# The stage behind the attention loop of a gated graph layer: first layers with rows on partitions, statistics by bn_stats, a new unit order, and the last tile strip by strip

## What was changed

The last of the 64 tiles is taken strip by strip, with the row of x sums behind the second strip. Behind the loop the first layer of a unit has rows on partitions: one bank per 128 rows x 512 features. VectorE adds the bias (loaded as rows), takes bn_stats and bn_aggr; GpSimd takes 1/std; ScalarE applies scale and offset; TensorE transposes the result in eight blocks of 128 x 128 per unit, and Silu reads that from PSUM. The centring of weights and bias is gone, as are `variance`, `std_row` and the squares. The last four units in the order are now enhanced, enhanced, gate, gate; the lists of all engines are in new orders and finer pieces. Four slots replace six. GpSimd keeps the eight additions to the own rows and the 1/std.

```diff
+BIAS_AT = 91520
 # attend: the loop
-        for t in range(TILES):
-            begin, final = t == 0, t == TILES - 1
+        for t in range(TILES - 1):
...
+        t = TILES - 1
+        for name in ("x_column", "g_hi", "g_lo", "w_hi", "w_lo"):
+            pe.wait_ge(sem[name], FK if name == "x_column" else TILES)
+        for s in range(STRIPS):
+            high, low = w_hi[:, t % WS, s * P:(s + 1) * P], w_lo[:, t % WS, s * P:(s + 1) * P]
+            nc.tensor.matmul(ps[:, s, 0:FE], high, g_hi[:, t % GR], start=False, stop=False)
+            nc.tensor.matmul(ps[:, s, 0:FE], high, g_lo[:, t % GR], start=False, stop=False)
+            nc.tensor.matmul(ps[:, s, 0:FE], low, g_hi[:, t % GR], start=False, stop=True).then_inc(sem["strip"], 1)
+            if s == FK - 1:
+                for k in range(FK):
+                    last = nc.tensor.matmul(ps[:, k, COLS - P:COLS], xpart[...].broadcast_to([P, P]), keep["ident"][:, :], start=True, stop=True)
+                last.then_inc(sem["x_row"], 1)
...
-        def late_mean(t):
...
+            if c == CHUNKS - 1:
+                sp.wait_ge(sem["x_slice"], SLICES)
+                for b, n in enumerate(("g1_b", "fe1_b")):
+                    sp.dma_start(bias[:, b], d[n].partition_broadcast(P)).then_inc(sem["in_bias"], 16)
 # after: the stage behind it
-    ENHANCED, GATE = (0, 1, 6, 7), (2, 3, 4, 5)
-    UNITS, SLOTS, TWO = 2 * QUARTERS, 6, 2
+    ENHANCED, GATE = (0, 1, 4, 5), (2, 3, 6, 7)
+    UNITS, SLOTS, TWO, LAST = 2 * QUARTERS, 4, 2, QUARTERS - 1
...
-        def first_layer(u):
-        def variance(u):
-        def std_row(u):
-        def second_layer(u):
...
+        def first(u, s):
...
+            out = bank(pe, ("first", u, s), "y", u * QS + s + 1)
...
+            for i, (k, part_hi, part_lo) in enumerate(parts):
+                if is_gate(u) and i == FK:
+                    pe.wait_ge(sem["ha_lo"], q + 1)
+                nc.tensor.matmul(out, part_hi, hi[n][:, k], start=(i == 0), stop=False)
+                nc.tensor.matmul(out, part_hi, lo[n][:, k], start=False, stop=False)
+                last = nc.tensor.matmul(out, part_lo, hi[n][:, k], start=False, stop=(i == len(parts) - 1))
+            last.then_inc(sem["first_mm"], 1)
+
+        def flip(u, s, pairs):
+            pe.wait_ge(sem["yn"], u * QS + s + 1)
+            for i in pairs:
+                out = halves(bank(pe, ("flip", u, i), "v", u * GK + 2 * i + 2) if s == 0 else made("flip", u, i))
+                for b in range(2):
+                    m = 2 * i + b
+                    last = nc.tensor.transpose(out[:, b, s * P:(s + 1) * P], y[:, u % SLOTS, s, m * P:(m + 1) * P], ident[:, :])
...
+        second(6, 0, (2, 3)), second(6, 1), second(7, 0, (0, 1)), second(7, 0, (2, 3)), back(2, 0), back(2, 1), second(7, 1), back(3, 0), back(3, 1)
 # ScalarE
-            nc.scalar.activation(sq[:, u % SLOTS, 2:4], y[:, u % SLOTS, 2:4], ACT.Square).then_inc(sem["sq"], 1)
+        def normalise(u, s):
+            act.wait_ge(sem["off"], u + 1)
+            nc.scalar.activation(y[...], y[...], ACT.Identity, bias=off[:, u, s:s + 1], scale=rs[:, u, s:s + 1]).then_inc(sem["yn"], 1)
+        def silu(u, m):
...
+            nc.scalar.activation(v[...], halves(made("flip", u, m // 2))[:, m % 2], ACT.Silu, bias=column(shift, m), scale=column(scale, m)).then_inc(sem["v"], 1)
...
+        nc.scalar.activation(keep["loc"][:, 0:1], keep["loc"][:, 0:1], ACT.Silu)
 # VectorE
-        def normalise(u):
+        def biased(u, s):
...
+            nc.vector.tensor_tensor(y[:, u % SLOTS, s], made("first", u, s), bias[:, 0 if is_gate(u) else 1], ALU.add).then_inc(sem["y"], 1)
+        def stats(u, s):
+            dve.wait_ge(sem["y"], u * QS + s + 1)
+            nc.vector.bn_stats(y_bn[:, u, s], y[:, u % SLOTS, s]).then_inc(sem["y_bn"], 1)
...
+        fused_stats(3, 1), moments(0, 3), fused_scaled(3, 0), fused_scaled(3, 1), shift(2), residual(3, 0), residual(3, 1), residual_stats(3, 0)
+        residual_stats(3, 1), moments(1, 3), last_norm(0), last_norm(1)
 # GpSimd: gone are
-        def square_sum(u):
-        def v_low_last(u):
-        def fuse_gated(q):
```

More of the change, by code:

```diff
@@ L162, in build @@
         ps = ctx.enter_context(nc.psum_tensor("ps", [P, BANKS, COLS], F32))
-        first, second = Arena(nc, ctx, "first", 93 * 1024), Arena(nc, ctx, "second", 69 * 1024)
+        first, second = Arena(nc, ctx, "first", BIAS_AT + 8 * G1), Arena(nc, ctx, "second", 69 * 1024)
         parts = [part(nc, d, keep, ps, sem, first, second) for part in (before, attend, after)]
@@ L770, in late_high @@
             second_free(act)
[L771 to L777, removed]
-        def late_mean(t):
[L781 to L789, removed]
+            high, _, values = late_part(i)
+            act.wait_ge(sem["in_late"], 16 * len(LATE))
+            nc.scalar.copy(high, values).then_inc(sem["late_hi"], 1)
         def x_slice(t):
@@ L960, in after, with bank @@
     ha_hi, ha_lo = last_part("ha_hi", [P, TWO, FK, QC], F32R), last_part("ha_lo", [P, TWO, FK, QC], F32R)
[L961 to L964, removed]
+    y = last_part("y", [P, SLOTS, QS, G1])
+    v_lo, v = first.overlaid("v", [P, SLOTS, GK, QC])
+    v_hi = last_part("v_hi", [P, SLOTS, GK, QC], F32R)
+    y_bn, y_mv = last_part("y_bn", [P, UNITS, QS, 6]), last_part("y_mv", [P, UNITS, QS, 2])
+    rs, off = last_part("rs", [P, UNITS, QS]), last_part("off", [P, UNITS, QS])
     tg = last_part("tg", [P, QUARTERS, FK, QC])
     bn, mv, sd, nm = last_part("bn", [P, 2, STRIPS, 6]), last_part("mv", [P, 2, STRIPS, 2]), last_part("sd", [P, 2, STRIPS]), last_part("nm", [P, STRIPS])
[L969 to L981, removed]
+    assert first.at <= BIAS_AT
+    bias = keep["bias"]
+    bank_of, bank_freed, taken = {}, {s: ("num", s + 1) for s in range(STRIPS)}, [0]
+    def bank(pe, job, name, count):
+        n = bank_of[job] = taken[0] % BANKS
+        taken[0] += 1
         reader, times = bank_freed[n]
@@ L1011, in gpsimd, with own_row @@
     def gpsimd(pool):
[L1012 to L1015, removed]
-        def square_sum(u):
[L1019 to L1024, removed]
+        def own_row(s):
+            nc.gpsimd.tensor_tensor(keep["x_own"][:, s], keep["x_own"][:, s], keep["ln_b"][:, :], ALU.add).then_inc(sem["xb"], 1)
         def inverse_std(u):
-            pool.wait_ge(sem["var"], u + 1)
-            nc.gpsimd.tensor_tensor(rs[:, u], var[:, u], keep["minus_half"][:, 0:QS], ALU.pow).then_inc(sem["rs"], 1)
+            pool.wait_ge(sem["y_var"], u + 1)
+            nc.gpsimd.tensor_tensor(rs[:, u], rs[:, u], keep["minus_half"][:, 0:QS], ALU.pow).then_inc(sem["rs"], 1)
         def row_std(i, q):
@@ L1085, in first_layer @@
             if is_gate(u):
-                pe.wait_ge(sem["ha_lo"], q + 1)
-                n, K, part_hi, part_lo = "g1_w", GK, gate_in(ha_hi, keep["hs_hi"]), gate_in(ha_lo, keep["hs_lo"])
-            else:
-                n, K, part_hi, part_lo = "fe1_w", FK, lambda k: keep["wh_hi"][:, g, k, at:at + QC], lambda k: keep["wh_lo"][:, g, k, at:at + QC]
-            for i in range(GK // 2):
-                out = bank(pe, f"first{u}", i, "y", u * GK + 2 * i + 2)
+                n, parts = "g1_w", [(FK + k, keep["hs_hi"][:, k, own], keep["hs_lo"][:, k, own]) for k in range(FK)]
@@ new lines, in first @@
+                parts += [(k, ha_hi[:, q % TWO, k, rows], ha_lo[:, q % TWO, k, rows]) for k in range(FK)]
+            else:
+                n, parts = "fe1_w", [(k, keep["wh_hi"][:, g, k, at:at + P], keep["wh_lo"][:, g, k, at:at + P]) for k in range(FK)]
+            for i, (k, part_hi, part_lo) in enumerate(parts):
[4 more added lines that the diff above has]
+                last = nc.tensor.matmul(out, part_lo, hi[n][:, k], start=False, stop=(i == len(parts) - 1))
@@ L1097, in variance @@
-        def variance(u):
-            pe.wait_ge(sem["sq_sum"], u + 1)
-            out = bank(pe, f"var{u}", 0, "var", u + 1)
-            for s in range(QS):
-                for b in range(2):
-                    last = nc.tensor.matmul(out[:, 0, s:s + 1], sq[:, u % SLOTS, b, s * P:(s + 1) * P], in512, start=(b == 0), stop=(b == 1))
-            last.then_inc(sem["var_mm"], 1)
-        def std_row(u):
-            pe.wait_ge(sem["rs"], u + 1)
-            out = bank(pe, f"std{u}", 0, "t", (u + 1) * 2)
-            for s in range(QS):
-                last = nc.tensor.matmul(out[:, 0, s * P:(s + 1) * P], rs[:, u, s:s + 1].broadcast_to([P, P]), ident[:, :], start=True, stop=True)
-            last.then_inc(sem["rs_mm"], 1)
@@ L1112, in second_layer @@
-        def second_layer(u):
-            def parts(k):
-                if u < UNITS - 1:
-                    pe.wait_ge(sem["v_lo"], u * 2 + k // 2 + 1)
-                else:
-                    pe.wait_ge(sem["v_lo_last"], k // 2 + 1)
-            n = "g2_w" if is_gate(u) else "fe2_w"
-            reader, count = ("tg" if is_gate(u) else "he", (quarter(u) + 1) * FK)
-            out = bank(pe, f"second{u}", 0, reader, count)
```

(155 more changed lines are left out.)

221 lines of the change are left out of this document (104 added, 117 removed).

## The program it belongs to

```python
# h = x [8192, 256]; adj [8192, 8192] int32, sparse with a full diagonal; _ln = layer norm with gain and bias
Wh = h @ W
e = Wh @ a_src + (Wh @ a_dst).T
e = where(e > 0, e, 0.2 * e); e = where(adj > 0, e, -9e15)
h_attn = softmax(e, axis=1) @ Wh
h_enh = silu(_ln(Wh @ fe1_w + fe1_b, fe_ln_g, fe_ln_b)) @ fe2_w + fe2_b        # 256 -> 512 -> 256
hs = ...                                                    # a state branch, row by row of Wh, [8192, 256]
comb = concatenate([h_attn, hs], axis=1)                                        # 512 wide
g = sigmoid(silu(_ln(comb @ g1_w + g1_b, g_ln_g, g_ln_b)) @ g2_w + g2_b)        # 512 -> 512 -> 256
fused = g * h_attn + (1.0 - g) * hs + h_enh
out = _layernorm(x + _ln(fused, ln_g, ln_b))
```

## Baseline

| what | us |
|---|---|
| three runs | 380.38 (median), 377.06, 391.36 |
| profiled execution, span of its slowest core (0) | 378.2 |
| spans of the eight cores in it | 369.7 to 378.2 |
| loop's last product (line 746) ends | 277.3 |
| TensorE busy over the span | 335.2 (89%) |
| VectorE busy | 296.5 (78%) |
| ScalarE busy | 219.6 (58%) |
| GpSimd busy | 47.7 (13%) |
| last instruction that the chain of waits shows | 375.1 (VectorE, line 1314), then the last store |

### One profiled run, no edit

The page is one execution under the profiler, slowest core; times in us unless marked ns, Lnnn a source line. Parts: engine busy times, 40 slices in busy tenths (PEclk is TensorE's granted clock), DMA queues, the critical chain, the costliest instruction groups (busy, mean ns, idle before and its releaser), DMA issues.

```text
span 378.2 us, 6669 instructions; the slowest of 8 cores (369.7 to 378.2 us)
## 1 busy us (share of the span) xinstructions
PE 335.2 (89%) x2419; PEld 309.0 (82%) x2419; DVE 296.5 (78%) x531; ACT 219.6 (58%) x378; POOL 47.7 (13%) x57
## 2 busy tenths in 40 slices
PE   0939999979999999997999998999988999999830
PEld 0626575649999999997999898999988999999720
DVE  1356899769999999886999999999844245349996
ACT  3554372544645556846877775774356682597611
POOL 0100000000000000015000000000014114347642
PEclk9979999998999999998999999999999999999875
DMA  6895469807989999579999988970000000000002
GB/s 121 240 280 220 169 221 278 323 0 243 291 257 322 330 304 319 220 219 299 340 356 331 320 259 285 300 270 0 4 2 3 2 0 2 2 0 3 0 29 83
DMA packets 24485, 68.52 MB, mean 181 GB/s; under 512 B 2304, under 2 KB 15488, under 8 KB 19328
## 3 DMA queue, kind: packets, MB, share of 16 engines
q1 hardware_dynamic: 24448, 68.06, 55.5%
HBM read 67.00 MB, written 1.05 MB: 180 GB/s over the span
## 4 chain that ended last, share of the span: by engine, by line
PE 66%; DVE 15%; DMA 6%; issue 6%; SPq 2%; ACT 2%; POOL 2%; POOLq 0%; DVEq 0%; ACTq 0%
PE ps L746 14%; PE ps L743 12%; PE ps L742 11%; PE ps L128 7%; PE ps L129 6%; PE ps L130 6%; DVE ring_w_lo L844 4%; DVE ring_m L838 4%; PE ps L385 4%; DMA tiny<-D 3%; DMA ring_xt_slot<-xt_slices 3%; PE ps L331 2%; PE ps L1102 1%; DVE gate_num L1301 1%; DVE gate_bn L1278 1%
## 5 line engine op out<-in xcount | busy, mean ns | idle before, releaser
L742 PE MATMUL ps<-ring_g_hi,ring_w_hi 128*128 128x258 f32 x512 | 127.8, 286 | 2.6 <-ACT ring_w_hi L763 2.6
L743 PE MATMUL ps<-ring_g_lo,ring_w_hi 128*128 128x258 f32 x512 | 127.0, 285 | 0.0
L742 PEld LDWEIGHTS ps<-ring_g_hi,ring_w_hi 128*128 128x128 f32 x512 | 98.3, 192 | 3.0 <-issue 3.0
L743 PEld LDWEIGHTS ps<-ring_g_lo,ring_w_hi 128*128 128x128 f32 x512 | 98.6, 193 | 0.2 <-issue 0.2
L763 ACT ACTIVATE ring_w_hi<-ring_m 128x1024 fp32r<-128x1024 f32 x64 | 67.5, 1055 | 36.1 <-DVE ring_m L838 36.0
L838 DVE SCALAR_TENSOR_TENSOR ring_m<-he,q_all,ring_adj 128x1024 f32<-128x1024 f32 x64 | 82.5, 1289 | 1.9 <-ACT he L475 1.9
L844 DVE SCALAR_TENSOR_TENSOR ring_w_lo<-ring_m,ring_w_hi 128x1024 fp32r<-128x1024 f32 x64 | 78.9, 1232 | 6.0 <-ACT ring_w_hi L763 6.0
L746 PE MATMUL ps<-ring_g_hi,ring_w_lo 128*128 128x258 f32 x512 | 73.6, 287 | 4.7 <-DVE ring_w_lo L844 4.6
L746 PEld LDWEIGHTS ps<-ring_g_hi,ring_w_lo 128*128 128x128 f32 x512 | 66.7, 191 | 6.3 <-DVE ring_w_lo L844 6.3
L757 ACT ACTIVATE ring_g_hi<-ring_x_in,f_all 128x258 fp32r<-128x258 f32 x64 | 32.1, 503 | 26.1 <-PE ps L746 21.0
L851 DVE SCALAR_TENSOR_TENSOR ring_g_lo<-ring_x_in,f_all,ring_g_hi 128x258 fp32r<-128x258 f32 x64 | 31.9, 498 | 1.1 <-ACT ring_g_hi L757 1.1
(11 more groups left out here) (200 smaller groups left out, 595.2 us busy)
## 6 DMA issues: line engine op xcount, KB each, us to landing
ring_adj<-adj_chunks SPq DMA_DIRECT2D x32, 1024.0 KB, 8.2
early_x_sb<-x_chunks SPq DMA_DIRECT2D x8, 1024.0 KB, 11.6
ring_x_in<-x_chunks SPq DMA_DIRECT2D x32, 256.0 KB, 8.7
ring_xt_slot<-xt_slices SPq DMA_DIRECT2D x16, 512.0 KB, 9.2
early_xt_raw<-xt_own SPq DMA_DIRECT2D x4, 256.0 KB, 7.5
long_W_hz_raw<-W_hz SPq DMA_DIRECT2D x1, 1024.0 KB, 11.3
late_g_w_raw<-g_w SPq DMA_DIRECT2D x1, 1024.0 KB, 8.9
late_fe_w_raw<-fe_w SPq DMA_DIRECT2D x2, 512.0 KB, 16.2
```

The lines of the kernel that those rows point to most:

```text
L742: nc.tensor.matmul(ps[:, s, 0:FE], w, g_hi[:, t % GR], start=begin, stop=False)
L743: nc.tensor.matmul(ps[:, s, 0:FE], w, g_lo[:, t % GR], start=False, stop=False)
```

## A guess before measuring

TensorE was taken to bound the stage behind the loop up to about 357 us, then VectorE's list. Savings 3.8 + 1.6 + 7.5 - 4 gave about 9, with part of the allowance unused 11: 380.4 to 369.5 us, range 363 to 377.

## Measured

The edit saved 5.8% of the run time.

| | us |
|---|---|
| kernel before, median of the runs beside it | 379.55 |
| changed kernel, median of 4 runs | 356.39 (355.98 to 357.31) |
| ratio, 95% interval | 0.942 (0.940 to 0.945): faster |
| profiled execution: own time, span of its slowest core (7) | 355.98, 353.9 |
| TensorE, VectorE, ScalarE, GpSimd busy | 324.8, 306.0, 209.1, 19.4 |

A forecast was written before the change was run, and what follows sets the result against it.

The forecast's parts named there:

- TensorE's work: Stage behind the loop: new transposes replacing variance and 1/std matmuls save 2.8 us, halving first-layer matmuls another 1 us.
- The head: Start of the stage behind the loop, TensorE busy 2.05 of 3.70 us: about 1.6 us of this gap close.
- The stalls: Stage behind the loop: VectorE's work grows from about 60 to 71 us and should follow; 4 us allowed for stalls.
- Where TensorE stops setting the pace: Stage behind the loop: TensorE binds up to about 357 us, then VectorE's list sets the pace for 21 us.
- The tail: Behind the last second layer: VectorE's list falls from 17.1 to some 8.5 us; 13 to 14 us instead of 21.
- The other side: Stage behind the loop: VectorE waits 35 of 42 idle us, kernel 385; within 2%: 0.30, slower by over 2%: 0.06.

## Looking back

### Why the prediction was wrong

The change was forecast to save 11 us, 380.4 to 369.5, with a range of 363 to 377. It saved 22, to 356.4, from 378.7 for the kernel before in the runs beside it; the lower starting point is another 1.7 us. The direction and the pacing engine were right and two terms of the sum were right. Three steps failed: new waits that never came, the place where TensorE stops setting the pace, and the loop, which stood in no term.

**What set the time.** Behind the loop TensorE sets the pace for most of the stage, and VectorE's list sets the end of it. The stage fell from 101 to 83.5 us on every core. TensorE's part got shorter, from 74.0 to 70.1 us, though it now holds nearly all of the second layers, and what follows on VectorE's list shrank from 27.1 to 13.3 us. VectorE has more work in all (69.6 us instead of 59.6), but 60.0 of it run beside TensorE instead of 36.6. That TensorE's work counts is shown by runs: with each new transpose done twice the changed kernel took 7.1 us more, for 6.9 us more of TensorE, and in the kernel before, leaving out the squares and the 6.6 us of variance matmuls took 6 us off. With each bn_stats of the first layers done twice, 8.8 us more of VectorE, the changed kernel took 0.3 us more and its stage 2.0 us more on the mean of the cores. The shorter end, the closed head and the gaps that went were read from the traces; no run isolates them. Another 5 us came from the loop, where no arithmetic of a tile had changed.

**TensorE's work: right.** 2.8 us was forecast for transposes in place of the variance and 1/std matmuls, and 1 us for halving the first layer's matmuls; the traces show 3.7 and 0.7. (One 256-column product every 0.116 us was a misreading: 344 instructions in 40 us, one-column matmuls and transposes among them. A product takes 0.118.)

**The head: right.** 1.6 us of the gap behind the loop was to close; 2.3 us did, since the first product of a first layer now starts 0.12 us behind the loop's last one. The strip order alone was not tried.

**The stalls: the first step that failed.** I allowed 4 us for new waits, as VectorE's work would grow from 60 to 71 us and each unit passes more engines; half of that stayed in the 11 us. VectorE's work did grow (to 69.6), and TensorE waited for nothing. The same step missed that the kernel before had waits to lose: 3.4 us by starts, 2.3 of them behind 340 us, where "busy up to about 357 us" had been read from a window that ends at 340. The largest, 1.64 us of idle time, came from list order: VectorE's next normalising passes, waiting for TensorE's broadcast of 1/std, stood ahead of the low part that TensorE wanted. It stayed when GpSimd's late work was moved (1.64 us) and when the squares were left out (1.63 us). In the changed kernel no pass of VectorE in a first layer waits for a broadcast by TensorE, and no such gap is left; that this is why was read from the lists and not isolated.

**Where TensorE stops setting the pace: the second.** The forecast had TensorE bind up to 357 us and VectorE's list for 21 us behind it. The chain of waits left TensorE at 351.1 us, right at that gap, and the last two second layers ran beside VectorE's list. So the slow stretch behind the gap (3.8 us at a granted clock of 0.55, 1.8 us longer for its products) is no separate cost: it is on three cores of eight, and the other five took as long without it. When GpSimd's late work was given to VectorE, TensorE was done 1.5 us sooner and the stage was 1.1 us longer.

**The tail: a size.** 7.5 us less was forecast, from 21 us that began at 357. The last second-layer product was at 360.6, so there were 17.6 us to shorten, and 11.7 remain: 5.9 less. VectorE's work behind that product was forecast at 8.5 us, and it is 8.5; the 17.1 it was set against is 13.6. The order of units and the finer pieces were not tried alone.

**The loop: not in the sum.** It gave 5.3 us that no term of the forecast holds. The queue of loads no longer waits for the weight means ahead of the own rows (before, it issued nothing from 144.8 to 154.4 us on core 1). And GpSimd's eight additions to those rows now wait for the loop's last tile but one: inside the loop they took 6.5 to 10.7 us, depending on the core, instead of 5.8, and on core 1 VectorE's passes beside them took 1.76 us instead of 1.27. VectorE has almost no slack there: 29.45 of 30 us busy on that core. Both edits made in the kernel before took it from 378.5 to 374.5 us, ratio 0.987 (0.982 to 0.991); the queue's wait alone made 376.2, as the additions only moved with the load. By the loop's length the two make 3.8 of the 5.3 us; where the rest comes from stays open.

The Trainium skill, on the page SBUF — State Buffer, section "Who interferes with whom", has the rule for this: a VectorE instruction with two inputs in SBUF contends with a GpSimd instruction that reads SBUF. The trace agrees, as the passes that grew from 1.27 to 1.76 us read two tiles of SBUF. The same section calls the shared ports an exclusive lock; of that the trace shows only that both engines took longer.

**The sums.** Forecast: 3.8 (TensorE's work), 1.6 (head) and 7.5 (tail), less 2 for waits, 11 us. Measured by starts: 4.4, 2.3 and 5.9, no new wait, 5.2 in old gaps and the slow stretch, and 5.3 in the loop, 23 us.

**The other side.** The way to no gain was that VectorE would go on idling 35 us in the stage under fixed lists. It idled 13.8 (83.4 less 69.6).

### What to carry to other kernels

Find the engine without gaps, read it in windows up to its very last instruction, follow the chain of waits to where it leaves that engine, and price the engine's gaps as well as its work: here the waits of TensorE that went (2.3 and 3.4 us) were worth more than the matmuls saved (4.4). Before a slow stretch is priced, look whether cores without it were any faster: here they weren't. Work of an engine that follows is cheap beside the pacing engine (2.0 us for 8.8) and dear behind it, so move it forward, as long as the lists never make the pacing engine wait for it. Read every moved wait in a diff, also in the load queue and on GpSimd: two of them, outside the stage that was rewritten, made about 4 of the 22 us.

### What the runs showed of the hardware

- bn_stats of 512 elements took 0.684 us, of 256 elements from PSUM 0.418, an addition of 512 from PSUM 0.683: the statistics cost VectorE no more than the pass that adds the bias.
- A product of 512 columns took 0.23 us between starts, one of 256 columns 0.118: half as many matmuls of the same columns saved 0.7 of 34.3 us.
- Four 128 x 128 transposes took 0.44 us, the eight matmuls of a variance with one column each 0.79: a matmul with a single column was no cheaper than a transpose.
- GpSimd's eight additions of 256 elements took 5.8 us beside the stage's mixed passes and 6.5 to 10.7 us inside the loop.
- The same wait of TensorE, 1.64 us, was followed by 3.8 us at a granted clock of 0.55 to 0.61 on three cores and of 1.00 on five, in one execution of one kernel.
